# A second plain block of 256 outputs instead of 512, and 13 Strassen pairs instead of 12

## What was changed

Block 1 is 256 outputs wide (8 pieces of W of four matmuls of 128x256), so NP, the number of pairs, goes from 12 to 13. The second W block shrinks to 16 KB a partition, and the W slots of pair 0 and sA1 get other homes, so tanh of pair 0 waits for no matmul. At the seam the orders of VectorE, ScalarE, GpSimd and TensorE change: the eviction of tile 6 moves between the second and the third sum of sA5; stores and residual loads move forward; the row broadcasts ("R") move behind the five early tiles of block 1.

```diff
-DS = NO * 512
+WIDE = [512, 256]
+PIECES = [16, 8]
+FIRST = [0, 512]
+DS = sum(WIDE)
+W0 = sum(PIECES)
 NP = (D - DS) // 256
-TANH_BEFORE = [1, 4, 7, 10, 13, 16, 20, 26]
+TANH_BEFORE = [1, 4, 7, 10, 13, 16, 20, 24]
...
-    for p in range(7, PPB):
-        todo += second(p)
-        if p in (8, 12):
-            todo.append(("R", (8, 12).index(p)))
-    for ot in range(1, NO):
-        for t in range(EARLY if ot == 1 else 0, NT):
-            todo += [("U", t, ot, p) for p in range(PPB)]
+    todo += second(7)
+    for t in range(EARLY, NT):
+        if t < EARLY + 2:
+            todo.append(("R", t - EARLY))
+        todo += [("U", t, 1, p) for p in range(PIECES[1])]
...
-    wp = [part(early, 40, 32), part(late, 0, 32)]
+    wp = [part(early, 40, 32), part(late, 0, 16)]
...
-    sA5, sA2, sA1 = part(early, 0, 16), part(early, 16, 16), part(late, 0, 16)
+    sA5, sA2, sA1 = part(early, 0, 16), part(early, 16, 16), part(early, 48, 16)
...
-    for i, n in enumerate(["B22", "B12", "B11", "B21", "S6", "S7"]):
-        slot[n, 0], slot[n, 1] = part(early, 48 + 4 * i, 4), part(late, (16, 20, 24, 28, 48, 40)[i], 4)
+    for i, n in enumerate(["B22", "B12", "B11", "B21"]):
+        slot[n, 0], slot[n, 1] = part(late, 16 + 4 * i, 4), part(late, 4 * i, 4)
+    for i, n in enumerate(["S6", "S7"]):
+        slot[n, 0], slot[n, 1] = part(early, 64 + 4 * i, 4), part(late, 48 - 8 * i, 4)
... # GpSimd
+            if t == 6:
+                for i in range(6):
+                    serve(i)
+                for i in range(3):
+                    load_res(closed[i][0])
-        for i in range(NT - 1):
-            serve(i)
+        serve(NT - 2)
+        for i in range(3, 6):
+            load_res(closed[i][0])
... # VectorE
         for i in range(4):
+            if i == 2:
+                evict(6)
             add_tile(i, tiles(sA5), quarter(0, 0), quarter(0, 1), ALU.add)
         vector.drain().then_inc(s_sa, 1)
-        evict(6)
...
-        evict(7)
-        evict(8)
-        evict(9)
-        vector.wait_ge(s_grp, NT + 4)
+        for i in range(7, NT + EARLY):
+            evict(i)
         for i in range(4):
             add_tile(i, quarter(0, 1), quarter(0, 1), quarter(1, 1), ALU.subtract)
         vector.drain().then_inc(s_sa, 1)
         sums(0, ["S6", "D12"])
-        for i in range(10, 8 + EARLY):
+        evict(NT + EARLY)
+        sums(0, ["S7", "D21"])
+        for i in range(NT + EARLY + 1, NG):
             evict(i)
-        sums(0, ["S7", "D21"])
         for i in range(4):
-            if i > 0:
-                evict(8 + EARLY + i - 1)
             add_tile(i, quarter(1, 0), quarter(1, 0), quarter(0, 0), ALU.subtract)
... # ScalarE
-            if j == 0:
-                scalar.wait_ge(s_grp, last_of[0] + 1)
-            elif j == 1:
+            if j == 1:
                 scalar.wait_ge(s_grp, NG)
... # TensorE, plain blocks
-            for q in range(2):
-                k = 2 * p + q
-                mm = tensor.matmul(acc[bank_of[t, ot]][:, :],
+            n = WIDE[ot]
+            for k in range(each * p, each * (p + 1)):
+                mm = tensor.matmul(acc[bank_of[t, ot]][:, 0:n],
                                    h2T[:, t * D + k * 128:t * D + (k + 1) * 128],
-                                   wp[ot % 2][:, k * 512:(k + 1) * 512],
-                                   start=(k == 0), stop=(k == 2 * PPB - 1))
+                                   wp[ot][:, k * n:(k + 1) * n],
+                                   start=(k == 0), stop=(k == 31))
```

More of the change, by code:

```diff
@@ L21 @@
 NO = 2
-PPB = 16
 PW = 1024
@@ L96, in products @@
     def products(t):
-        todo.extend(("U", t, 0, q) for q in range(PPB))
+        todo.extend(("U", t, 0, q) for q in range(PIECES[0]))
     def second(p):
         return [("U", t, 1, p) for t in range(EARLY)]
-    for p in range(PPB):
+    for p in range(PIECES[0]):
         filler = [("U", t, 0, p) for t in joined]
@@ L136, in build_nc @@
     x_h = nc.dram_tensor("x", [NT * NCH * 128, CW], F32, kind="ExternalInput")
-    w_h = nc.dram_tensor("wpieces", [(NO * PPB + NP * 8) * 128, PW], F32, kind="ExternalInput")
+    w_h = nc.dram_tensor("wpieces", [(W0 + NP * 8) * 128, PW], F32, kind="ExternalInput")
     xt_h = nc.dram_tensor("xt", [D - DS, TOK], F32, kind="ExternalInput")
@@ L250, in build_nc @@
             bank_of[u[1], u[2]], bank_free[u[1], u[2]] = free.pop(0)
-        if u[0] == "U" and u[3] == PPB - 1:
+        if u[0] == "U" and u[3] == PIECES[u[2]] - 1:
             closed.append((u[1], u[2]))
@@ L269, in build_nc @@
     last_banks = [(pbank[LAST], pfree[LAST]), pool.pop(0)]
-    W0 = NO * PPB
     def quarter(i, j):
@@ L329, in _ @@
             elif kind == "b":
-                sync.dma_start(bb[c][:, :],
-                               bass.AP(br_h, c * 512, [[0, 128], [1, 512]])).then_inc(s_b0[c], 16)
+                sync.dma_start(bb[c][:, 0:WIDE[c]],
+                               bass.AP(br_h, FIRST[c], [[0, 128], [1, WIDE[c]]])).then_inc(s_b0[c], 16)
             else:
@@ L346, in _ @@
             for q in QUARTERS:
-                sync.wait_ge(s_so[p, q], 16 * (NP // 2 - ((p, q) == ((NP - 1) % 2, (0, 0)))))
+                sync.wait_ge(s_so[p, q], 16 * ((NP + 1 - p) // 2 - ((p, q) == ((NP - 1) % 2, (0, 0)))))
         sync.wait_ge(s_last, 32)
@@ L365, in serve @@
             gpsimd.wait_ge(s_ev, i + 1)
-            gpsimd.dma_start(y_h[t * 128:(t + 1) * 128, ot * 512:(ot + 1) * 512],
-                             base[t][:, :]).then_inc(s_y[t], 16)
+            gpsimd.dma_start(y_h[t * 128:(t + 1) * 128, FIRST[ot]:FIRST[ot] + WIDE[ot]],
+                             base[t][:, 0:WIDE[ot]]).then_inc(s_y[t], 16)
         def load_res(t):
             gpsimd.wait_ge(s_y[t], 16)
-            gpsimd.dma_start(base[t][:, :],
-                             x_h[NCH * t * 128:(NCH * t + 1) * 128, 512:1024]).then_inc(s_rb[t], 16)
+            gpsimd.dma_start(base[t][:, 0:WIDE[1]],
+                             x_h[NCH * t * 128:(NCH * t + 1) * 128, FIRST[1]:DS]).then_inc(s_rb[t], 16)
         def first_base(t):
@@ L419, in _ @@
             load_xt(0, q)
+        load_res(closed[NT - 2][0])
         serve(NT - 1)
[L421 to L428, removed]
+        load_res(closed[NT - 1][0])
+        for i in range(NT, NT + EARLY):
             serve(i)
@@ L431, in _ @@
             load_xt(1, q)
+        gpsimd.wait_ge(s_rc, 4)
+        for q in QUARTERS:
+            residual(0, q)
         for i in range(NT + EARLY, NG):
@@ L515, in evict @@
             t, ot = closed[i]
+            out, bank = base[t][:, 0:WIDE[ot]], acc[bank_of[t, ot]][:, 0:WIDE[ot]]
             if ot == 1:
@@ L519, in evict @@
                 vector.wait_ge(s_b0[ot], 16)
-                vector.scalar_tensor_tensor(base[t][:, :], base[t][:, :], s1a[:, t:t + 1], bb[ot][:, :],
-                                            ALU.mult, ALU.add)
+                vector.scalar_tensor_tensor(out, out, s1a[:, t:t + 1], bb[ot][:, 0:WIDE[ot]], ALU.mult, ALU.add)
                 vector.drain()
+                vector.wait_ge(s_grp, i + 1)
+                vector.scalar_tensor_tensor(out, bank, b1a[:, t:t + 1], out, ALU.add, ALU.add).then_inc(s_ev, 1)
             else:
                 vector.wait_ge(s_tmp, t + 1)
[L525 to L531, removed]
+                vector.wait_ge(s_grp, i + 1)
+                vector.tensor_tensor(out, bank, out, ALU.add).then_inc(s_ev, 1)
         vector.memset(eps[:, :], EPS)
@@ L614, in _ @@
         sums(0, ["S6", "D12"])
-        for i in range(10, 8 + EARLY):
+        evict(NT + EARLY)
+        sums(0, ["S7", "D21"])
+        for i in range(NT + EARLY + 1, NG):
             evict(i)
-        sums(0, ["S7", "D21"])
         for i in range(4):
-            if i > 0:
-                evict(8 + EARLY + i - 1)
             add_tile(i, quarter(1, 0), quarter(1, 0), quarter(0, 0), ALU.subtract)
         vector.drain().then_inc(s_sa, 1)
-        vector.wait_ge(s_grp, NG)
         for i in range(4):
@@ L658, in tanh_piece @@
         def tanh_piece(w):
-            ot, p = divmod(w, PPB)
-            if p == 0 and ot >= 2:
-                scalar.wait_ge(s_grp, last_of[ot - 2] + 1)
+            ot = int(w >= PIECES[0])
+            p = w - ot * PIECES[0]
             scalar.wait_ge(s_w[w % RING], 16 * (w // RING + 1))
-            scalar.activation(wp[ot % 2][:, p * PW:(p + 1) * PW], wr[w % RING][:, :],
+            scalar.activation(wp[ot][:, p * PW:(p + 1) * PW], wr[w % RING][:, :],
                               AF.Tanh, bias=0.0, scale=kk[:, :]).then_inc(s_wt, 1)
@@ L697, in copy_rows @@
                 scalar.copy((srow, brow)[half][:, 512 * i:512 * (i + 1)], acc[6 + i][:, :]).then_inc(s_rc, 1)
-        scalar.wait_ge(s_st, 1)
-        scalar.copy(rowsT[:, :], ptr[0][0:48, 0:128]).then_inc(s_rt, 1)
         while w < W0:
@@ L703, in _ @@
             w += 1
-        copy_rows(0)
         def store(j, q, read):
@@ L710, in _ @@
         for j in range(NP + 1):
```

(42 more changed lines are left out.)

## What the kernel has to compute

```python
# x: (1, 8192, 4096) f32; kk = aa = 1
def attn(x):                       # one score for each l: its softmax is 1, so msg = q
    b, c, l = x.shape              # (1, 8192, 4096): b = 1
    q = transpose(x, (2, 0, 1)); prob = softmax(einsum('lnc,lmc->lnm', q, q) / sqrt(c))
    return x + transpose(einsum('lnm,lmc->lnc', prob, q), (1, 2, 0))
def ffn(x, W, bias, kk, aa):
    return einsum('bsi,oi->bso', x, aa * tanh(kk * W)) + bias     # W is 4096 x 4096
x = x + attn(layernorm(x))         # = x + 2 * layernorm(x)
x = x + ffn(layernorm(x), W, bias, kk, aa)
```

## Where the time went without the edit

| what | before |
|---|---|
| time, median of 3 | 466.23 us (465.82 to 467.61) |
| the profiled execution: its time, its span | 466.94 us, 465.4 us |
| TensorE (PE) busy | 433.2 us, 93% of the span |
| VectorE (DVE) busy | 307.6 us, 66% |
| ScalarE (ACT), GpSimd (POOL) busy | 186.1 us, 219.9 us |
| longest wait of PE between 60 and 300 us | 4.0 us, for the eviction at L531 (VectorE) |
| granted clock of PE from 120 to 140 us | 0.91, and 1.00 in every later stretch of 20 us |

### Its profile

How to read it: one execution, slowest core, us unless ns; L and a number is a source line. 1 busy time by engine, 2 the same in 40 slices (tenths; PEclk the granted TensorE clock), 3 DMA queues, 4 the chain that set the end, 5 groups by cost and what they waited for, 6 DMA issues and landing times.

```text
span 465.4 us, 7204 instructions; the slowest of 8 cores (461.5 to 465.4 us)
## 1 busy us (share of the span) xinstructions
PE 433.2 (93%) x2240; PEld 208.6 (45%) x2255; DVE 307.6 (66%) x480; ACT 186.1 (40%) x174; POOL 219.9 (47%) x204
## 2 busy tenths in 40 slices
PE   3756789999699999999999999999999999999997
PEld 3633344455244444444444444444444444444444
DVE  3888774857702899898665757575757575758552
ACT  0677765666262423142515151424233333333000
POOL 0333334354530762855647374736464655557500
PEclk9869999999899999999999999999999999999999
DMA  7999999968789969769997979798969797976301
GB/s 201 322 326 337 315 275 316 286 206 271 232 231 224 268 246 252 285 214 302 290 321 225 311 198 310 221 273 253 278 221 272 254 286 227 271 252 227 114 24 69
DMA packets 37622, 116.40 MB, mean 250 GB/s; under 512 B 4944, under 2 KB 5200, under 8 KB 37584
## 3 DMA queue, kind: packets, MB, share of 16 engines
q1 hardware_dynamic: 24624, 84.43, 60.1%
q0 software_dynamic: 5760, 18.88, 14.1%
q10 hardware_dynamic: 7200, 12.62, 7.4%
HBM read 99.14 MB, written 16.78 MB: 249 GB/s over the span
## 4 chain that ended last, share of the span: by engine, by line
PE 73%; DMA 10%; DVE 5%; SPq 4%; DVEq 3%; issue 2%; POOL 1%; ACT 1%; POOLq 0%; ACTq 0%
PE acc L812 60%; PE acc L790 12%; DMA wr<-wpieces 10%; SPq L315 4%; DVE stats L471 2%; DVEq L558 1%; DVE early L541 1%; ACT early L663 1%; SPq L322 1%; DVEq L570 1%; DVE late L531 0%; DVEq L597 0%; POOL early L358 0%; DVE parts L584 0%; PE acc L755 0%
## 5 line engine op out<-in xcount | busy, mean ns | idle before, releaser
L721 ACT ACTIVATE late<-wr,consts_sb 128x1024 bf16<-128x1024 f32 x48 | 53.1, 1143 | 94.7 <-DMA wr<-wpieces 39.0
L721 ACT ACTIVATE early<-wr,consts_sb 128x1024 bf16<-128x1024 f32 x48 | 53.4, 1143 | 88.0 <-DMA wr<-wpieces 46.1
L812 PE MATMUL acc<-h2T,late 128*128 128x512 bf16 (+1 forms) x400 | 85.0, 371 | 0.5 <-DVE late L562 0.5
L812 PE MATMUL acc<-h2T,early 128*128 128x512 bf16 x384 | 84.8, 379 | 0.0
L790 PE MATMUL acc<-early,h2T 128*128 128x512 bf16 x249 | 61.0, 391 | 11.4 <-ACT early L663 6.7
L412 POOL TENSOR_TENSOR late<-late,early 128x512 f32<-128x512 f32 x24 | 35.8, 1491 | 51.0 <-DMA late<-xt 45.8
L412 POOL TENSOR_TENSOR early<-early 128x512 f32<-128x512 f32 x24 | 34.4, 1434 | 52.3 <-DMA early<-xt 40.1
L812 PEld LDWEIGHTS acc<-h2T,late 128*128 128x128 bf16 x400 | 39.0, 98 | 44.8 <-issue 1.0
L812 PEld LDWEIGHTS acc<-h2T,early 128*128 128x128 bf16 x384 | 37.6, 98 | 45.3
L790 PE MATMUL acc<-late,h2T 128*128 128x512 bf16 x248 | 56.3, 379 | 0.4
L575 DVE SCALAR_TENSOR_TENSOR early<-acc,early 128x512 f32<-128x512 f32 x48 | 33.2, 692 | 34.7 <-PE acc L812 30.9
(11 more groups left out here) (67 smaller groups left out, 432.6 us busy)
## 6 DMA issues: line engine op xcount, KB each, us to landing
wr<-wpieces SPq DMA_DIRECT2D x128, 512.0 KB, 8.6
early<-x SPq DMA_DIRECT2D x18, 512.0 KB, 14.3
early<-xt POOLq DMA_DIRECT2D x24, 256.0 KB, 6.6
late<-xt POOLq DMA_DIRECT2D x24, 256.0 KB, 6.9
yt<-early ACTq DMA_DIRECT2D x24, 256.0 KB, 5.1
yt<-late ACTq DMA_DIRECT2D x23, 256.0 KB, 6.1
y<-late POOLq DMA_DIRECT2D x16, 256.0 KB, 4.4
early<-x SPq DMA_DIRECT2D x12, 256.0 KB, 15.1
```

The lines of the kernel that those rows point to most:

```text
L721: scalar.activation(slot[b, j % 2][:, k * PW:(k + 1) * PW], wr[w % RING][:, :], AF.Tanh, bias=0.0, scale=kk[:, :]).then_inc(s_wt, 1)
L812: mm = tensor.matmul(acc[bank][:, 128 * cols.start:128 * cols.stop], slot[b, j % 2][:, k * 128:(k + 1) * 128], a[:, cols, k * 128:(k + 1) ...
```

## Measured

Slower: a run takes 0.64% more time than it did.

The changed kernel took 469.41 us in the median of 6 runs; the kernel before, run beside it, 466.12 us. The ratio is 1.0064 with a 95% interval of 1.0036 to 1.0091: slower, where 461.0 us was forecast. The profiled execution took 467.74 us, with a span of 466.1 us on its slowest core. One of the six runs fell into a slower state (491.68 us, two cores at a granted clock of 0.918); the ratio goes by the other five.

A forecast was written before the change was run, and what follows sets the result against it. TensorE was taken to set the end, with VectorE setting M4 of pair 1 at 173.5 us; the 262.0 us of before and one pair of 24.2 give a 459.7 us span, with 1.3 us more 461.0 us, range 457.8 to 465.5.

The forecast's parts named there:

- Less work on TensorE: Plain block 256 columns narrower: 55.3 us of matmuls out, 28.3 to 29.4 plus 24.2 in, 1.7 to 2.8 us less.
- The eviction of tile 6 behind two sums instead of four: Before tile 7: eviction ends some 2.8 us earlier and 16 matmuls may run at full speed, 2.8 to 4.8 us less.
- Pair 0 starts at 139 to 141 us: Start of the first Strassen pair on TensorE, at 171.76 us before, could move to 139 to 141 us.
- TensorE's chain is whole from the start of pair 0 on but for one short break: TensorE sets the end: from 171.76 us one short break, from 203.36 us to 462.6 us none.
- VectorE needs 41.5 us from the early evictions to the difference of pair 1: From near 132 us, 21 operations at 1.42 us, nine product reads and three evictions take about 41.5 us, to 173.5 us.
- 1 to 3 us lost again at the seam: VectorE's difference of pair 1 comes at 173.5 us, TensorE would be there at 170.4 to 172.5: 1 to 3 us lost.
- The way to the other side: If the 21 sums ran at 1.8 us each beside GpSimd's work: VectorE 8 us later, time about 469 us; slower 0.07.

## Looking back

### Why the prediction was wrong

The seam is meant here as the nine products from M5 of pair 0 to M4 of pair 1; M1 to M7 are the seven products of a pair. The main cause: the change brings TensorE to the seam 34.7 us earlier, but GpSimd's residual of pair 0 (x times a row, plus a row: eight operations, 15 us) still runs from 153 to 168.5 us. It lay ahead of the seam before and now lies in its middle, beside VectorE's last sum of h. That sum takes 8.71 us there instead of 4.63. TensorE waits 3.64 us for the sum B11+B22, which VectorE makes behind it, and the 32 matmuls behind the wait take 9.63 us instead of 7.07 at a lower granted clock. These are 6.2 us of the 10.9 us that the seam takes more.

Runs show it. With only the residual's work left out, at its late place, the kernel took 0.9935 times the time before instead of 1.0064, which is 6 us less, and that wait was gone. With the residual moved ahead of GpSimd's waits for stores, and the second-block residual of tile 7 in a buffer of its own, it took 0.9957; with that buffer alone 1.0075. With only VectorE's waits for the residual taken away from the reads of products and the work kept, it took 1.0036, which the intervals do not tell from the changed kernel.

The other 4.2 us on the slowest core are M6's wait of 2.50 us and the slower matmuls behind it (8.75 us instead of 7.07). They are not the residual's: M6 needs the fourth sum of h, which took 4.62 us but started late, and with the residual's work left out M6 still waited 2.88 us.

- Less work on TensorE, 1.7 to 2.8 us: right, and a little more. 64 narrow matmuls took 7.00 us from start to start, 0.109 us each, so 256 take 28.0 us, just below the forecast 28.3 to 29.4; that is 3.1 us less work.
- The eviction of tile 6 behind two sums instead of four, 2.8 to 4.8 us (its two parts, 2.8 and 1.8 us, add up to 4.6): right in kind, and larger. It ended at 115.6 us, TensorE ran on into tile 7 without a wait (4.0 us before), and the 16 matmuls behind it took 3.61 us instead of 5.30.
- Pair 0 starts at 139 to 141 us: better than that, 136.93 us on the slowest core. (The forecast's own terms, taken from 171.76 us, give 140.0 to 143.1; and its 1.3 us between span and time was 1.5 us in the profiled execution before and 1.6 after.)
- TensorE's chain is whole from the start of pair 0 on but for one short break: misread. The break before is VectorE's, from 192.5 to 203.4 us, with TensorE idle for only 0.52 us of it. VectorE was level with TensorE at the end of the seam, so a seam that starts earlier goes by VectorE.
- VectorE needs 41.5 us from the early evictions to the difference of pair 1 on which M4 waits: this is the step that failed. It took 50.3 us (129.1 to 179.4). The count put VectorE's waits at nothing. They were 8.9 us: 4.08 for tanh of B21, 2.76 for the residual of tile 7's second block, whose load stood behind the store of 16.6 us, 1.12 for GpSimd's residual, and 0.91 that the profile puts down to TensorE. It also took every sum at 1.42 us, whoever works beside it. Thirteen of the 21 ran at about 1.2 us, four at 1.7 us, and the four beside the residual at 2.2 us, 4.1 us more than alone. Together they took 30.9 us where 29.8 were forecast, so the total came out nearly right by luck: the slowed sums used up what the others had saved. GpSimd's order, which sets both the place of the residual and that load, was in the diff and was not followed.
- 1 to 3 us lost again at the seam: it was 10.9 us, and 7.8 us in the medians of the eight cores. On the slowest core TensorE's waits are 6.7 us, and 4.2 us are matmuls at the lower clock after them (two stretches of 32 at 8.75 and 9.63 us instead of 7.07), a term the forecast left out for the seam although it had one for the wait before tile 7.
- The way to the other side, all 21 sums at 1.8 us beside GpSimd's work, VectorE 8 us later and 469 us: the number came (469.41 us), and VectorE took 8.8 us more than forecast, but mostly not that way. The 21 sums took 30.9 us and not 37.8; four were slowed by the residual, and the rest was waits and the clock.

With the residual first and its work left out the ratio is 0.9897 (0.9865 to 0.9929), where the forecast stood at 461.0/466.23 = 0.9888: nearly all of the missing time comes back with these two edits, which take away the work beside the sums and the wait for tile 7's residual together. What is left of the seam in that run, 36.3 us against 31.1 us for nine products of 3.455 us, goes with waits for W of pair 0 (1.9 and 4.1 us of VectorE); that cause was read from the trace and not tested by a run.

### What to carry to other kernels

When a change pulls one engine's stage forward, list for every other engine what its own written order and waits hold back, above all work that was hidden ahead of that stage: it doesn't come along by itself. Here 15 us of work stood at the same time before and after for different reasons, first an input that came late, then two waits for stores on the engine that also computes, one of which the change had put ahead of it. Taking the other of these waits away did not help (1.0075 times the time before), since this one held the work too. An operation's duration from a row holds only with the same neighbours: look at what the other engines did in that row's stretch before a sum is made from it. And a sum of durations is not yet a stretch: ask at each step what it waits for.

### What the runs showed of the hardware

- VectorE's sums with both inputs in SBUF (128x2048, bf16) take 1.22 us in the mean alone and 2.23 us beside GpSimd's additions and multiplications of 128x512 in f32; these take 1.27 us alone and 2.06 to 2.25 us beside them. VectorE's reads of products, with one input in PSUM, took 0.69 us in both kernels. The Trainium skill, "SBUF — State Buffer", section "Who interferes with whom", says that a VectorE instruction with two SBUF inputs contends with a GpSimd instruction that reads SBUF, and that the port pair they share is an exclusive lock. The trace agrees on who is hit. How long the lock is held it doesn't show: 2.23 us lies below 1.22 + 1.27 = 2.49 us, so some of the two recorded durations overlaps.
- Stores of 256 KB issued by GpSimd took 4.4 us in the median before; after, GpSimd waited 11.0 to 16.6 us for the one that it issued behind four loads of 256 KB, while the DMA engines were busy for 0.97 of the time from 120 to 140 us. With these loads behind it, GpSimd waited 8.6 to 12.2 us.
- TensorE came out of an idle time of 2.5 us with a granted clock of 0.79 over the next 8 us. In the run with the residual first, 16 matmuls took 5.30 us after a wait of 2.63 us, and 3.62 us otherwise. Not every such wait is followed by that: in the run whose reads did not wait for the residual, two products took their 7.07 us behind a wait of 3.67 us.
